# One graph attention layer on one core: weights for the weighing in PSUM, a second copy of them in the rows' columns, edge lists copied in pieces

**Profile.** How to read it: one execution, slowest core, us unless ns; L and a number is a source line. 1 busy time by engine, 2 the same in 40 slices (tenths; PEclk the granted TensorE clock), 3 DMA queues, 4 the chain that set the end, 5 groups by cost and what they waited for, 6 DMA issues and landing times.

```text
span 2597.6 us, 53978 instructions
## 1 busy us (share of the span) xinstructions
PE 2246.3 (86%) x12483; PEld 1542.0 (59%) x12483; DVE 2085.6 (80%) x4738; ACT 1054.1 (41%) x3136; POOL 1764.9 (68%) x1674
## 2 busy tenths in 40 slices
PE   2899968888889888888899888988889888899985
PEld 2566636665666666666666666666566565566663
DVE  3577658887888888888888888888888888888884
ACT  0233234444444444444444444444344444444442
POOL 5000037777777777777777777777777777777775
PEclk7899978899999999999989989999989999999997
DMA  1677767776787777777777777777677777777777
GB/s 58 212 256 259 258 202 219 214 233 205 224 239 219 232 230 231 229 230 220 231 230 234 227 222 224 230 232 218 205 220 235 209 235 218 219 232 230 233 231 156
DMA packets 294403, 574.15 MB, mean 221 GB/s; under 512 B 71602, under 2 KB 178865, under 8 KB 294371
## 3 DMA queue, kind: packets, MB, share of 16 engines
q0 software_dynamic: 128400, 420.84, 56.1%
q1 hardware_dynamic: 124451, 95.33, 11.6%
q10 hardware_dynamic: 41536, 57.82, 6.5%
HBM read 473.32 MB, written 102.24 MB: 222 GB/s over the span
## 4 chain that ended last, share of the span: by engine, by line
POOL 50%; PE 21%; issue 18%; DMA 6%; SPq 2%; DVE 1%; POOLq 1%; DVEq 0%; ACT 0%; ACTq 0%
POOL kv L587 50%; PE bank L646 6%; DMA kv<-kv_rows,src_l 5%; PE bank L743 5%; PE bank L650 3%; PE bank L718 2%; SPq L387 1%; PE bank L760 1%; PE bank L636 1%; PE bank L761 1%; PE bank L704 1%; PE bank L753 1%; POOLq L584 0%; DVE tn L1279 0%; DMA kv<-x 0%
## 5 line engine op out<-in xcount | busy, mean ns | idle before, releaser
L587 POOL DMA_INDIRECT kv<-kv_rows,src_l x1605 | 1728.9, 1077 | 806.9 <-issue 483.1
L1205 DVE TENSOR_TENSOR prod<-kv,bank 128x512 f32<-128x512 f32 x848 | 542.9, 645 | 332.6 <-DMA kv<-kv_rows,src_l 291.0
L743 PE MATMUL bank<-kv,onehot 128*128 128x264 f32 x3150 | 790.0, 399 | 5.3
L718 PE MATMUL bank<-qs,onehotT 128*128 128x256 bf16 x4788 | 697.3, 292 | 4.9 <-DVE prod L1205 4.5
L743 PEld LDWEIGHTS bank<-kv,onehot 128*128 128x128 f32 x3150 | 600.6, 197 | 131.6 <-issue 22.4
L718 PEld LDWEIGHTS bank<-qs,onehotT 128*128 128x128 bf16 x4788 | 458.1, 103 | 163.9 <-issue 52.8
L1212 DVE TENSOR_REDUCE score<-prod 128x32 f32<-128x1024 f32 (+1 forms) x424 | 476.3, 1143 | 0.1
L1289 DVE TENSOR_TENSOR kv<-kv 128x1024 f32<-128x1024 f32 (+1 forms) x420 | 474.7, 1150 | 0.4 <-DMA z_first<-sum_rows 0.4
L939 ACT ACTIVATE onehot<-bank 128x512 f32<-128x512 f32 (+1 forms) x420 | 235.8, 561 | 275.7 <-PE bank L688 275.0
L986 ACT ACTIVATE yy<-yy,ln 128x256 f32<-128x256 f32 x107 | 64.2, 600 | 529.1 <-DVE ln L1324 529.1
L948 ACT ACTIVATE onehotT<-bank 128x512 bf16<-128x512 f32 (+1 forms) x428 | 237.0, 555 | 1.2 <-PE bank L704 0.9
(11 more groups left out here) (192 smaller groups left out, 2192.8 us busy)
## 6 DMA issues: line engine op xcount, KB each, us to landing
kv<-kv_rows,src_l POOLq DMA_INDIRECT x1605, 3.9
kv_rows<-kv ACTq DMA_DIRECT2D x49, 512.0 KB, 2.8
qs<-q_rows SPq DMA_DIRECT2D x108, 192.0 KB
q_rows<-kv ACTq DMA_DIRECT2D x49, 384.0 KB, 3.4
sum_rows<-acc SPq DMA_DIRECT2D x105, 132.0 KB
result<-yy SPq DMA_DIRECT2D x107, 128.0 KB
last_rows<-yy SPq DMA_DIRECT2D x107, 128.0 KB
xr<-res_rows SPq DMA_DIRECT2D x105, 128.0 KB, 3.5
```

Of the source, the lines that this page charges most:

```text
L587: pool.indirect_dma_start(out=kv[:, c.slot, g, 0:2 * D], out_offset=None, in_=kv_dram, in_offset=bass.IndirectOffsetOnAxis(ap=src_l[:, c.s ...
L718: last = nc.tensor.matmul(ps_q[(k.slot * NQ + q) % 3][:, (g - g0) * D:(g - g0 + 1) * D], onehotT[:, k.slot, g], qs[:, k.slot, part], start ...
L743: last = nc.tensor.matmul(ps_agg[:, 0:WC], onehot[:, g], kv[:, c.slot, g, D:D + WC], start=(g == 0), stop=(g == G - 1))
L1205: v.tensor_tensor(prod[:, q // 2 % 2, g0 % 4:g0 % 4 + gn], kv[:, k.slot, g0:g0 + gn, 0:D], ps_q[(k.slot * NQ + q) % 3][:, 0:gn * D].rearra ...
```

**Starting point.**

- median of 3 runs: 2580.0 us (2574.29 to 2585.42)
- the profiled execution: 2600.11 us, its span 2597.6 us
- granted TensorE clock, mean: 0.916 of full speed
- chain that ended last: POOL 50%, PE 21%, issue 18%, DMA 6%, the rest 5%
- 400 to 1000 us, 600 us: PE busy 528.22, DVE 509.68, ACT 261.56, POOL 468.02 (434 gathers); clock 0.93; DMA share 0.76
- first gather: starts at 358.6 us
- x tiles from the third on: their issues begin at 64.35 us

**Task.**

```python
k, q, v = (h @ W.T + b).reshape(n, H, DK)          # for Wk, Wq, Wv
k = einsum('nhd,hde->nhe', k, rel_att); v = einsum('nhd,hde->nhe', v, rel_msg)
score = einsum('ehd,ehd->eh', q[dst], k[src]) * rel_pri / sqrt(DK)
m = segment_max(score, dst); ex = exp(score - m[dst]); z = segment_sum(ex, dst)
agg = segment_sum(v[src] * (ex / z[dst])[:, :, None], dst)
y = (agg.reshape(n, 256) @ Wa.T + ba) * sigmoid(skip) + h * (1 - sigmoid(skip))
out = layernorm(x + y)
```

**Change tried.** The weights are written twice by ScalarE: first into a PSUM tile, WTS, from which VectorE now weighs the values, then into the columns of the gathered rows, from which TensorE sums them. The product of the carried sum with its weight waits for the second and no longer shares the last group's signal: TensorE waits for it before the last group's sums alone. The transposes into the same PSUM bank wait until the chunk before has been weighed. The long copies of a single row of the edge lists are cut: 1906 elements into 15 pieces of 127 and one element, 1881 elements into one element and 10 pieces of 188. The three zero fills of DRAM rows are issued behind the x tile loads.

```diff
@@ single rows of the edge lists
-                sp.dma_start(bass.AP(pad.tensor, F + 2, [[RW, 1], [1, EC + 1]]),
-                             bass.AP(arr.tensor, 0, [[EC, 1], [1, EC + 1]])).then_inc(pads_in, 16)
-                sp.dma_start(bass.AP(pad.tensor, (J - 1) * RW + F + 1, [[RW, 1], [1, L]]),
-                             bass.AP(arr.tensor, (J - 1) * EC - 1, [[EC, 1], [1, L]])).then_inc(pads_in, 16)
+                sp.dma_start(bass.AP(pad.tensor, F + 2, [[EC // A0, A0], [1, EC // A0]]),
+                             bass.AP(arr.tensor, 0, [[EC // A0, A0], [1, EC // A0]])).then_inc(pads_in, 16)
+                sp.dma_start(bass.AP(pad.tensor, F + 2 + EC, [[1, 1], [1, 1]]),
+                             bass.AP(arr.tensor, EC, [[1, 1], [1, 1]])).then_inc(pads_in, 16)
+                sp.dma_start(bass.AP(pad.tensor, (J - 1) * RW + F + 1, [[1, 1], [1, 1]]),
+                             bass.AP(arr.tensor, (J - 1) * EC - 1, [[1, 1], [1, 1]])).then_inc(pads_in, 16)
+                sp.dma_start(bass.AP(pad.tensor, (J - 1) * RW + F + 2, [[(L - 1) // A1, A1], [1, (L - 1) // A1]]),
+                             bass.AP(arr.tensor, (J - 1) * EC, [[(L - 1) // A1, A1], [1, (L - 1) // A1]]))\
+                    .then_inc(pads_in, 16)
@@ the x tile loads now stand before the zero fills
+            with sp.Fori(0, PL - 1) as i:
+                for b in range(2):
+                    x_next = sp.snap(i * (2 * STEP) + (b + 2) * STEP)
+                    load_tile(Tile2(i, b + 2), x_next)
+            load_tile(Tile2(PL, 0), (N - 2 * P) * D)
             sp.wait_ge(zero_rdy, 1)
             sp.dma_start(rows1(res_dram, N * D), zero_rows).then_inc(zeros_in, 16)
...
-            with sp.Fori(0, PL - 1) as i:
...
@@ the weights in PSUM
+        WTS = ps_small[:, 2 * P + 3 * H:2 * P + 3 * H + G * H].rearrange("p (g h) -> p g h", g=G)
@@ TensorE
             def tails_T(c):
                 pe.wait_ge(tail_rdy, c.at())
+                pe.wait_ge(w_rdy, c.plus(-1).at(NT))
@@ aggregate(c, t)
                 pe.wait_ge(w_rdy, c.at(NT, t + 1))
+                if t == 0:
+                    pe.wait_ge(exz_rdy, c.at())
+                if t == F // 4:
+                    pe.wait_ge(first_rdy, c.at())
@@ ScalarE: weight_columns follows weights at once
             def weights(c):
                 act.wait_ge(d_rdy, c.at())
-                nc.scalar.activation(kv[:, c.slot, :, 2 * D:2 * D + H], dexp[:, :, :], ACT.Exp).then_inc(ex_rdy, 1)
+                nc.scalar.activation(WTS, dexp[:, :, :], ACT.Exp).then_inc(ex_rdy, 1)
+
+            def weight_columns(c):
+
+                act.wait_ge(d_rdy, c.at())
+                nc.scalar.activation(kv[:, c.slot, :, 2 * D:2 * D + H], dexp[:, :, :], ACT.Exp).then_inc(exz_rdy, 1)
@@ VectorE, weigh(c, t)
-                ins = v.tensor_tensor(vals, vals, bc(kv[:, c.slot, g0:g0 + gn, 2 * D:2 * D + H], 2, DK), ALU.mult)
-                if t == F // 4:
-                    mark["weigh"] = lapped(ins)
-                else:
-                    ins.then_inc(w_rdy, 1)
-
-            def first_weight(c, at):
-
-                settle(at, mark["weigh"])
+                v.tensor_tensor(vals, vals, bc(WTS[:, g0:g0 + gn], 2, DK), ALU.mult).then_inc(w_rdy, 1)
+
+            def first_weight(c):
+
+                v.wait_ge(exz_rdy, c.at())
+                v.wait_ge(carry_in, c.at(32))
                 first = kv[0:1, c.slot, F, 2 * D:2 * D + H]
-                v.tensor_tensor(first, first, z_first[0:1, :], ALU.mult).then_inc(w_rdy, 1)
+                v.tensor_tensor(first, first, z_first[0:1, :], ALU.mult).then_inc(first_rdy, 1)
```

More of the change, by code:

```diff
@@ L90, in gnn_program @@
     assert J - 1 <= P
+    A0 = max(a for a in range(1, 17) if EC % a == 0)
+    A1 = max(a for a in range(1, 17) if (L - 1) % a == 0)
     NPAIR = -(-N // (2 * P))
@@ L315, in gnn_program @@
         ex_rdy = event("ex_rdy")
+        exz_rdy = event("exz_rdy")
+        first_rdy = event("first_rdy")
         w_rdy = event("w_rdy", NT)
@@ L403, in _ @@
                              zero_rows[:, 0:QW // 4].bitcast(BF16)).then_inc(zeros_in, 16)
-            with sp.Fori(0, PL - 1) as i:
[L405 to L408, removed]
             n = turns(sp)
-            sp.wait_ge(pads_in, 192)
+            sp.wait_ge(pads_in, 256)
             sp.wait_ge(zeros_in, 48)
@@ L575, in _ @@
             pool.wait_ge(zeros_in, 48)
-            pool.wait_ge(pads_in, 192)
+            pool.wait_ge(pads_in, 256)
             n = turns(pool)
@@ L1023, in _ @@
                     weights(c)
+                    weight_columns(c)
                     copy_onehotT(n2, 1)
@@ L1265, in first_max @@
                 v.wait_ge(carry_T, c.at())
+                v.wait_ge(ex_rdy, c.at())
                 lapped(v.tensor_copy(score[0:1, c.plus(1).slot, :, F], FIRST))
@@ L1344, in _ @@
             STEPS0 = count[0]
-            K_DVE = 57
+            K_DVE = 54
             n = turns(v)
@@ L1392, in _ @@
                     first_max(c)
-                    first_weight(c, c)
+                    first_weight(c)
                 assert count[0] == K_DVE, count
```

**Predicted.** GpSimd, issuing gathers back to back, was taken to bound the edge stage. From 2580 us, 150 us (edge stage) and 30 us (first stage) were subtracted to give 2400 us, range 2345 to 2480.

**Effect.** Run time went down by 6.6%.

The changed kernel took 2406.39 us (median of 4 runs, 2404.92 to 2407.89), the kernel before 2577.14 us beside it (4 runs). The ratio is 0.9342, with a 95% interval of 0.9308 to 0.9375. The profiled execution took 2407.89 us, its span is 2406.1 us.

The account below looks back on a forecast made before the run.

Parts of the forecast that it names:

- the edge stage: Stage bounded by GpSimd's back-to-back gathers: a chunk falls to 19.3 us, 1.4 us less, 105 times, 150 us.
- the first stage: TensorE idles 41.95 us for the third x tile; cutting list copies leaves some 10 us idle, about 30 us less.
- the long gathers: Edge stage: gathers held by VectorE's weighing, 204 us in all over 0.95 us each; expected to go with weights in PSUM.
- a full DMA queue: Edge stage rival: it, not VectorE, makes gathers long, so they stay; 2592 us; chance of slower 0.02.
- GpSimd's floor: Edge stage: a gather meeting nothing takes 0.95 us and 0.30 us of issue, 18.8 us for a chunk of 15.
- these waits: Edge stage: TensorE busy 18.2 and VectorE 17.6 us a chunk, with waits besides, so not all 204 us comes back.
- The second exp on ScalarE and TensorE's new waits: Edge stage: exp, 0.3 us a chunk, beside a half idle engine; in the rival both delay TensorE 0.4 us a chunk, 42 us.

**Why the prediction came out right in sum, and wrong in two of its terms.**

The kernel went from 2577 to 2406 us (ratio 0.934, 171 us less); 2400 us had been forecast, with 150 us from the edge stage and 30 us from the first stage. The cause of the gain was read rightly. That the sum is only 6 us off is in part luck: the edge stage gave 21 us more than forecast, and the first stage nothing.

**The cause, right.** The forecast read the long gathers as GpSimd held by VectorE's weighing, and that is what the runs show. In the kernel before, a weighing read values and weights both from SBUF, and 181 gathers beside weighings took 193.7 us more than 0.95 us each; all 1605 gathers took 1729 us. With the weights in PSUM no gather beside a weighing was long, and the 1605 gathers took 1530 us. With the weights read from SBUF again and nothing else put back, the kernel took 2559.7 us, 0.9969 (0.9924 to 1.0014) of the kernel before, and the mean gather went from 953 back to 1046 ns. With only the last two of four weighings reading SBUF it took 2487 us. So the main cause of the measured outcome is the place of one operand of the weighing: it is worth the 153 us from 2559.7 to 2406.4 us, although the weighing itself went only from 1150 to 1142 ns. The forecast's rival, a full DMA queue, is ruled out: the DMA share of the edge stage rose from 0.76 to 0.83 while the long gathers went.

The Trainium skill, "SBUF — State Buffer", section "SBUF: two separate sides", says that VectorE and GpSimd share a pair of SBUF ports, and that a VectorE instruction with two SBUF inputs, against a GpSimd instruction that reads SBUF, takes that pair for its whole length if it starts first, while GpSimd waits. The gather reads its row numbers from an SBUF tile, and the traces agree, with gathers that end 0.82 to 0.86 us after the weighing that held them. Further down in that section stands that a tensor_tensor did not stall a DMA of GpSimd's; here tensor_tensor instructions of 128x1024 did, and the measurement decides.

**The size of that term, too small.** The forecast said that a chunk would go from 20.7 to 19.3 us and not to GpSimd's floor of 15 x 1.25 = 18.8 us, because TensorE (86% busy) and VectorE (80%) had waits besides. In the trace a chunk takes 18.8 us. The step that failed counted these waits as lasting: they gave way. TensorE's idle time went from 2.5 to 1.2 us a chunk and VectorE's from 3.1 to 1.4, with VectorE's wait for gathered rows down from 291 to 118 us in all. TensorE's busy time fell too, from 18.3 to 17.6 us a chunk, as the granted clock of the stretch, a mean over its two levels of 1.2 and 2.4 GHz, rose from 0.93 to 0.98 of the higher one; but 18.3 us would already have fitted under the floor. The two engines came to lag a little behind GpSimd: from the end of the last gather to the end of the kernel it took 28.2 us in place of 21.2.

The 1.9 us a chunk is from the two profiled executions, where the gathers took 199 us less. The one of the kernel before took 2600 us, 23 us over the 2577 us of the median, and the forecast took its 20.7 us from it while it subtracted from the median. By the medians the edge stage gave 171 us, 1.6 us a chunk, against 150 and 1.4 forecast (161 to 178 us by the interval of the ratio; 162 us against the 2568 us that the kernel before took beside the experiments). So this term was 10 to 30 us too small, and not 50.

**The first stage, wrong.** TensorE idled 42 us there for the third x tile, and the forecast put the blame on a single-row list copy whose issue took 29 us; cut in pieces, it was to save 30 us. It saved nothing: the cut copy's issue still took 26.4 us and the idle time stayed at 41.8 us; with the old copies and the old order of the zero fills put back in the changed kernel it took 2405.2 us against 2406.4. The step that failed took the instruction with the long issue as the slow one. It only stood behind the slow one: the copy of 103 rows, 767 KB, whose own issue took 0.78 us. Cut into 96 and 7 rows, that copy let the single rows go out in 0.85 us, the x tile at 25.9 in place of 59.3 us, and the kernel took 2361.5 us, 45 us less. The slow copy could be seen in the trace of the kernel before, in this window of 34 to 48 us (the last two numbers are the DMA share and GB/s):

```profile
34.00:48.00 14.00, 0.00 (x0) 0.00 (x0) 1.69 (x3) 0.55 (x1) 5.70 (x14) 0.55 0.06 26
```

The Trainium skill, "DMA: Bandwidth & Descriptors", section "Why a DMA increments its semaphore by 16 and not by 1", says that such a DMA is spread over the largest number of engines up to 16 that divides its slowest dimension on both sides; 103 is prime, so by that rule it is one engine, and 96 rows are 16. The traces agree: the share of 0.06 is that of one of 16 engines, and with the rows cut it was 0.58 from 9 to 22 us in place of 0.18. No trace here names the engines, so that it was a single one is read from the share.

**The costs, right.** The second exp on ScalarE and TensorE's new waits were put at nothing and showed no cost: with the weights read from SBUF and both of these kept, the kernel was no slower than before, and in the changed kernel GpSimd never waited for either.

**What to carry to other kernels.**

Where GpSimd issues gathers back to back, look in the timeline for those that are longer than the rest and for what VectorE runs beside them; moving one input of a two-input instruction from SBUF to PSUM can free GpSimd without making VectorE faster. A DMA whose issue takes long can be waiting for the one ahead of it, so look at what that one moves, at what rate, and into how many equal parts its rows divide. Before saying that a second engine will hold the first back, compare its busy time per chunk with the first one's floor: TensorE's 18.3 us lay under 18.8 us, and the waits that it had besides shrank with the gathers. When a profiled execution is slower than the median, as by 23 us here, times read from it do not subtract from the median as they are.

**What the runs showed of the hardware that was not expected.**

- The hold depends on when the gather starts. From 1000 to 1600 us of the kernel before, 104 gathers overlapped a weighing and 49 of them were long. Those that began 0.18 us or more ahead of a weighing took their 0.95 us; those that began 0.08 to 0.74 us into the first or second weighing of a chunk were held. Those that began 0.15 us before the end of the first took 0.97 to 0.98 us, and so they too ended some 0.82 us after it. By an estimate from these numbers, a gather needs what the weighing holds about 0.13 us after its start (0.95 less 0.82 us). The hold was seen on one side only: weighings of 128x1024 took 1.21 us whether a gather was running at their start or not.
- A held gather does not always get through between two VectorE instructions. The third weighing begins about 0.02 us after the second ends. Gathers that began 0.60 to 0.62 us into the second took either about 1.43 us (19 of them, free at its end) or about 3.54 us (11, held through the next three instructions, two of them weighings). The 19 that began 0.11 us before the end of the third got through, with 0.95 us, although the fourth follows it as closely. The kernel with the weights read from SBUF again has both:

```profile
1067.67 3.55 POOL L597 DMA_INDIRECT kv<-kv_rows,src_l  x1 [0.30 <-issue]
...
1514.75 1.43 POOL L597 DMA_INDIRECT kv<-kv_rows,src_l  x1 [0.30 <-issue]
```

  What decides between them stays open.
- The hold shows in the spread of the runs too: 2540.41 to 2597.8 us in 13 runs of the kernel before and 2533.81 to 2582.66 us in 10 runs with the weights read from SBUF again, but 2404.92 to 2407.89 us in 4 runs of the kernel after. Two traces say how. In the profiled execution of the kernel before, of 2600.1 us, 43 gathers took over 3.4 us; in that with the weights read from SBUF again, of 2548.6 us, 24 did. These 19 gathers at 2.1 us more than a hold of 1.43 us are 40 of the 49 us between the two sums of gathers (1728.9 and 1679.6 us). That this makes the spread of all the runs is likely, but rests on two traces.
